# Layers 1 to 3 of a four-layer transformer: PSUM handed out per use, six tiles in one plan, wide scores, layer norm on GpSimd

**Trace summary.** The page is one execution under the profiler, slowest core; times in us unless marked ns, Lnnn a source line. Parts: engine busy times, 40 slices in busy tenths (PEclk is TensorE's granted clock), DMA queues, the critical chain, the costliest instruction groups (busy, mean ns, idle before and its releaser), DMA issues.

```text
span 1918.7 us, 30334 instructions
## 1 busy us (share of the span) xinstructions
PE 1651.8 (86%) x10867; PEld 1432.0 (75%) x10868; DVE 800.2 (42%) x1886; ACT 539.6 (28%) x1061; POOL 499.3 (26%) x893
## 2 busy tenths in 40 slices
PE   7799779937999997978998698899838999999994
PEld 6588659827999995856776476677628999999994
DVE  1546264651122125377467446856661111111113
ACT  2222121212222211333352233345312222222220
POOL 1011001135444423112112101311223444444441
PEclk9799879968999998988797699999658999999997
DMA  9200020058777521000000000000021330241204
GB/s 332 78 21 9 4 81 12 12 167 313 262 259 236 197 93 42 1 1 9 4 1 4 10 1 1 9 4 1 6 94 66 103 132 25 91 155 30 77 17 137
DMA packets 84164, 148.45 MB, mean 77 GB/s; under 512 B 31708, under 2 KB 66979, under 8 KB 77030
## 3 DMA queue, kind: packets, MB, share of 16 engines
q0 software_dynamic: 32256, 98.11, 14.6%
q1 hardware_dynamic: 51814, 49.15, 7.8%
HBM read 237.19 MB, written 32.15 MB: 140 GB/s over the span
## 4 chain that ended last, share of the span: by engine, by line
PE 70%; DVE 15%; issue 6%; DMA 4%; ACT 2%; POOL 1%; DVEq 0%; SPq 0%; POOLq 0%; ACTq 0%
PE ps L1817 15%; PE ps L1568 12%; PE ps L1826 7%; PE ps L1576 6%; PE ps L1702 5%; PE ps L1523 4%; PE ps L1559 3%; PE ps L1691 2%; DVE mx L1283 2%; PE ps L1723 2%; PE ps L1675 2%; PE ps L1459 2%; DVE probs L1280 2%; PE ps L1747 2%; DVE mx L992 1%
## 5 line engine op out<-in xcount | busy, mean ns | idle before, releaser
L1817 PE MATMUL ps<-x_inT,w_in 128*128 128x128 f32 x2560 | 291.4, 277 | 0.2 <-DMA w_in<-w_in,load_now 0.2
L1817 PEld LDWEIGHTS ps<-x_inT,w_in 128*128 128x128 f32 x2560 | 289.3, 193 | 0.8 <-ACT x_inT L715 0.4
L574 POOL TENSOR_SCALAR rstd<-mean_var 128x1 f32<-128x1 f32 x128 | 28.4, 222 | 775.0 <-DVE mean_var L957 774.8
L1568 PE MATMUL ps<-xnT,w_in 128*128 128x128 f32 x1536 | 175.2, 277 | 0.0
L1568 PEld LDWEIGHTS ps<-xnT,w_in 128*128 128x128 f32 x1536 | 173.5, 193 | 0.4
L1380 DVE TENSOR_TENSOR hid<-ps,act 128x512 f32<-128x512 f32 x80 | 55.3, 692 | 279.7 <-ACT act L924 279.7
L781 ACT ACTIVATE probs<-probs 128x616 f32<-128x616 f32 x128 | 90.9, 716 | 187.0 <-DVE probs L1284 105.7
L1459 PE MATMUL ps<-ident,xn 128*128 128x128 f32 x320 | 65.3, 315 | 90.7 <-DVE xn L962 48.9
L1826 PE MATMUL ps<-w_out,hid 128*128 128x256 f32 x640 | 141.5, 380 | 0.0
L715 ACT ACTIVATE xnT<-ps 128x256 f32<-128x256 f32 x208 | 74.2, 386 | 227.7 <-PE ps L1459 198.1
L1523 PE MATMUL ps<-ident,probs 128*128 128x128 f32 (+1 forms) x640 | 113.1, 325 | 26.8 <-DVE probs L1007 11.9
(11 more groups left out here) (254 smaller groups left out, 2629.0 us busy)
## 6 DMA issues: line engine op xcount, KB each, us to landing
sorted_dram<-zeros SPq DMA_DIRECT2D x6, 1024.0 KB, 10.1
xn<-sorted_dram SPq DMA_DIRECT2D x48, 128.0 KB
y_dram<-qT SPq DMA_DIRECT2D x48, 128.0 KB, 3.3
xn_dram<-xn POOLq DMA_DIRECT2D x32, 128.0 KB, 2.0
rows<-y_dram SPq DMA_DIRECT2D x8, 512.0 KB, 8.5
rel_dram<-rel_q SPq DMA_DIRECT2D x2, 1632.0 KB, 5.2
band_dram<-rel_q SPq DMA_DIRECT2D x2, 1264.0 KB, 4.4
x_all<-x SPq DMA_DIRECT2D x2, 1024.0 KB, 9.3
```

The source lines that it names most:

```text
L1568: last = mm(ps[s][:, a, f * P:f * P + P], w[:, kc, f * P:f * P + P], xnT[s][:, kc, :], start=kc == 0, stop=kc == KC - 1)
L1817: last = mm(ps[2 * s + 1 - n][:, a, f * BLK:(f + 1) * BLK], w_in3[s][:, a, kc, at:at + P], x_inT[s][:, kc, :], start=kc == 0, stop=kc == K ...
```

**Timings so far.**

| | us |
|---|---|
| median of 3 runs (1916.33 to 1931.52) | 1927.19 |
| span of the profiled execution | 1918.7 |
| TensorE busy (matmul) | 1651.8 (86%) |
| VectorE busy | 800.2 (42%) |
| ScalarE busy | 539.6 (28%) |
| GpSimd busy | 499.3 (26%) |
| layers 1 to 3, up to the experts of layer 3 | 752 to 1408 |

**Computes.**

```python
# attention of layers 1, 2 (3: no biases, the padding mask in place of the causal one); 16 heads of 16
qh, kh, vh = heads(q @ Wq.T + bq), heads(ctx @ Wk.T + bk), heads(ctx @ Wv.T + bv)
s = where(causal, einsum('bhqd,bhkd->bhqk', qh, kh) / 4, -inf)
x = x + merge(einsum('bhqk,bhkd->bhqd', softmax(s), vh)) @ Wo.T + bo
# FFN of layer 1
x = x + gelu(ln(x) @ U1 @ V1 + b1) @ U2 @ V2 + b2
# FFN of layer 2: per-row int8 of ln(x), per-column int8 of rhs
x = x + (q_lhs @ q_rhs) * lhs_scale * rhs_scale
```

**Patch.** Eight PSUM banks become one tensor: four banks are one unit for a tile's whole scores, the other four are units of one bank each. A new plan covers all 16 tiles with six in flight (no loop over batches), and gives every matmul step a unit and its turn; `bank_full` and `bank_free` count the turns. Scores are eight matmuls of 154 columns, each over a row group of 32 rows (two heads), a group to each bank. Maximum and subtraction are one instruction each over 1232 elements; masking writes a large negative number into PSUM ahead of them. The exponential is one instruction (two before). The value bias is multiplied through the output projection once, added to the output bias, and GpSimd adds the sum to x after the norm; the two bias matmuls of each tile go. GpSimd also does the normalisation itself. The GELU is two instructions of 512 (one of 1024 before). Keys for both batches are laid out once, ahead of the stage.

```diff
+FLOW2 = 6
+WIDE, UNITS = 4, 5
+def plan2():
+    steps = steps2()
...
+                start = max([ended["begin"], engine_free[engine]] + [
+                    ended[a] + (0.06 if steps[number[a]][1] == engine else HOP2) for a in after])
+                if takes:
+                    units = sorted((unit_free[u], u) for u in ((0,) if name in ("s1", "s2", "s3") else range(1, UNITS))
+                                   if unit_free[u] is not None)
...
+                best = min(best or (9e9,), (start, tl, -rest[i], i, time, units[0][1] if units else None))
...
-        ps = [ctx.enter_context(nc.psum_tensor(f"ps{s}", [P, 2, 512], F32)) for s in range(STREAMS)]
+        banks = ctx.enter_context(nc.psum_tensor("banks", [P, 8, 512], F32))
...
 # GpSimd
+            def norm2(k):
...
+                    link(nc.gpsimd.tensor_scalar(rstd[s][:, 1:2], mean_var[s][:, 1:2], EPS, None, ALU.add))
+                    link(nc.gpsimd.tensor_tensor(rstd[s][:, 0:1], rstd[s][:, 1:2], minus_half[:], ALU.pow))
+                    nc.gpsimd.tensor_scalar(xn[s][:], x_all[:, tl, :], mean_var[s][:, 0:1], rstd[s][:, 0:1],
+                                            ALU.subtract, ALU.mult).then_inc(xn2[s].sem, 1)
+            def add_bias(l):
...
+                    nc.gpsimd.tensor_tensor(x_all[:, tl, :], x_all[:, tl, :], bias2[:, l - 1, :], ALU.add)\
+                        .then_inc(biased2[s].sem, 1)
 # VectorE
-            def half2(l, half):
...
-                    for a in range(2):
...
-                        link(nc.vector.tensor_reduce(out=m, in_=src, axis=X, op=ALU.max))
-                        nc.vector.tensor_tensor(dst, src, rep(m, J), ALU.subtract).then_inc(st.p_sub.sem, 1)
+            def soft(l):
...
+                    if l == 3 or tl % TILES == 0:
...
+                        link(nc.vector.copy_predicated(
+                            scores, mask.unsqueeze(1).unsqueeze(1).to_broadcast([P, WIDE, 4, J]),
+                            rep(blocked[:, l // 3:l // 3 + 1].unsqueeze(1).to_broadcast([P, WIDE, 4]), J)))
+                    m = mx[s][:].rearrange("p (t h) -> p t h", t=WIDE)
+                    link(nc.vector.tensor_reduce(out=m, in_=scores, axis=X, op=ALU.max))
+                    nc.vector.tensor_tensor(
+                        probs[s][:, 0:HJ].rearrange("p (c t r j) -> p t c r j", c=KC, t=WIDE, j=J),
+                        scores.rearrange("p t (c r) j -> p t c r j", c=KC),
+                        rep(m.rearrange("p t (c r) -> p t c r", c=KC), J), ALU.subtract).then_inc(freed(f"s{l}", tl), 1)
 # TensorE
-                        mm(ps[s][:, a, 0:QUART], qT[s][D0 * a:D0 * a + D0, half, :],
-                           k_bd[D0 * a:D0 * a + D0, l - 1, half, :], start=True, stop=True).then_inc(st.s_ps.sem, 1)
+            def scores2(l):
...
+                    for c in range(KC):
+                        for g in range(WIDE):
+                            rows = slice(ROWS_T * g, ROWS_T * g + ROWS_T)
+                            last = mm(banks[:, g, 2 * c * J:2 * (c + 1) * J], qT[s][rows, c, :], k_bd[rows, b, l - 1, c, :],
+                                      start=True, stop=True)
...
-                    if l < 3:
-                        mm(ps[s][:, 0, 0:D], ones[:], bo2[l][:], start=True, stop=False)
...
-            with pe.Fori(0, B) as b:
-                for f, s, r in order(STEPS2, own):
-                    f(s, r)
+            for f, tl in order2(PE, own):
+                f(tl)
```

More of the change, by code:

```diff
@@ L91, in plan @@
         chain = []
-        for r in range(ROUNDS):
+        for r in range(rounds):
             for step in steps:
@@ L111, in plan @@
         free[engine] = start + held
[L112 removed]
+        ready[s] = start + time + (HOP1 if time else 0)
         at[s] += 1
@@ L138, with steps2, add @@
 GROUPS = 4
-PASSES = (B, NB0 // STREAMS, B, NB3 // MS3)
+PASSES = (B, NB0 // STREAMS, 1, NB3 // MS3)
 ROWS = NB0 * BLK
 NT = B * TILES
-PLAN = {steps: plan(steps) for steps in (STEPS1, STEPS2)}
+PLAN = {STEPS1: plan(STEPS1, ROUNDS)}
+FLOW2 = 6
+WIDE, UNITS = 4, 5
+PADDED = NCH * P
+ROWS_T = P // 4
+HOP2, TABLE2 = 0.2, 1.3
+def steps2():
+    found, last = [], None
+    def add(name, engine, time, *after, takes=False, empties=None):
+        found.append((name, engine, time, [a for a in after if a], takes, empties))
+        return name
+    for k in range(1, 7):
+        l = (k + 1) // 2
+        stats = add(f"stats{k}", DV, 0.66, last)
+        norm = add(f"norm{k}", PO, 1.5, stats)
+        if k == 4:
+            quant = add("quant", DV, 2.4, norm)
+            turned = add("quantT", PE, 0.15, quant, takes=True)
+            turned = add("quantTc", AC, 0.38, turned, empties="quantT")
+            y = add("qout", PE, 0.25, turned, takes=True)
+            last = add("qres", DV, 0.9, y, empties="qout")
+            continue
+        turned = add(f"xT{k}", PE, 0.23, norm, takes=True)
+        turned = add(f"xTc{k}", AC, 0.39, turned, empties=f"xT{k}")
+        if k == 2:
+            low = add("low", PE, 0.44, turned, takes=True)
+            low = add("lowc", AC, 0.27, low, empties="low")
+            up = [add(f"up{h}", PE, 0.88, low, takes=True) for h in range(2)]
+            up = [add(f"gelu{h}", AC, 0.62, up[h], empties=f"up{h}") for h in range(2)]
+            low = add("low2", PE, 1.76, *up, takes=True)
+            low = add("low2c", AC, 0.27, low, empties="low2")
+            y = add("fout", PE, 0.44, low, takes=True)
+            last = add("fres", DV, 0.42, y, empties="fout")
+        elif k == 6:
+            add("store", PO, 0.1, norm)
+            y = add("gate", PE, 0.15, turned, takes=True)
+            add("logits", DV, 0.16, y, empties="gate")
+        else:
+            bias = add(f"bias{l}", PO, 0.8, norm) if l < 3 else None
+            q = add(f"q{l}", PE, 0.88, turned, takes=True)
+            q = add(f"qc{l}", AC, 0.6 if l < 3 else 0.39, q, empties=f"q{l}")
+            scores = add(f"s{l}", PE, 0.96, q, takes=True)
+            soft = add(f"soft{l}", DV, 2.95 if l < 3 else 4.4, scores, empties=f"s{l}")
+            t = add(f"exp{l}", AC, 1.25, soft)
+            turned = []
+            for g in range(3):
+                t = add(f"t{l}_{g}", PE, (0.44, 0.44, 0.23)[g], t, takes=True)
+                turned.append(t)
+            turned = [add(f"tc{l}_{g}", AC, (0.6, 0.6, 0.39)[g], t, empties=t) for g, t in enumerate(turned)]
+            av = add(f"av{l}", PE, 2.25, *turned, takes=True)
+            att = add(f"att{l}", DV, 0.72, av, empties=f"av{l}")
+            turned = add(f"oT{l}", PE, 0.23, att, takes=True)
+            turned = add(f"oTc{l}", AC, 0.39, turned, empties=f"oT{l}")
+            y = add(f"out{l}", PE, 0.88, turned, takes=True)
+            last = add(f"res{l}", DV, 0.42, y, bias, empties=f"out{l}")
+    return found
@@ new lines, in plan2 @@
+def plan2():
+    steps = steps2()
+    number = {step[0]: i for i, step in enumerate(steps)}
+    rest = [0.0] * len(steps)
+    for i, (_, _, time, after, _, _) in reversed(list(enumerate(steps))):
+        rest[i] += time
+        for a in after:
+            rest[number[a]] = max(rest[number[a]], rest[i] + HOP2)
+    engine_free, loaded_table = dict.fromkeys((PE, AC, DV, PO), 0.0), "exp"
+    unit_free, unit_uses = [0.0] * UNITS, [0] * UNITS
+    slot_free, slot_tiles = [0.0] * FLOW2, [0] * FLOW2
+    flow, bank, lane, turn, done = [], {}, {}, {}, {}
+    waiting = list(range(NT))
+    while waiting or any(len(d) <= len(steps) for d in done.values()):
+        for s in range(FLOW2):
+            if waiting and slot_free[s] is not None:
+                tl = waiting.pop(0)
+                lane[tl], turn[tl], done[tl] = s, slot_tiles[s], {}
+                slot_tiles[s] += 1
+                done[tl]["begin"], slot_free[s] = slot_free[s], None
+        best = None
+        for tl, ended in done.items():
+            if len(ended) > len(steps):
+                continue
+            for i, (name, engine, time, after, takes, _) in enumerate(steps):
+                if name in ended or any(a not in ended for a in after):
+                    continue
+                start = max([ended["begin"], engine_free[engine]] + [
+                    ended[a] + (0.06 if steps[number[a]][1] == engine else HOP2) for a in after])
+                units = []
+                if takes:
+                    units = sorted((unit_free[u], u) for u in ((0,) if name in ("s1", "s2", "s3") else range(1, UNITS))
+                                   if unit_free[u] is not None)
+                    if not units:
+                        continue
+                    start = max(start, units[0][0] + HOP2)
+                if engine == AC and name[:3] in ("exp", "gel") and name[:3] != loaded_table:
+                    time += TABLE2
+                best = min(best or (9e9,), (start, tl, -rest[i], i, time, units[0][1] if units else None))
+        start, tl, _, i, time, unit = best
+        name, engine, _, _, takes, empties = steps[i]
```

(214 more changed lines are left out.)

412 lines of the change are left out of this document (185 added, 227 removed).

**After the run.** Change in run time: -6.5%.

The changed kernel takes 1795.34 us (median of 4 runs, 1792.07 to 1799.2) against 1921.76 us for the kernel before (median of 4, 1913.84 to 1931.52): a ratio of 0.935, 95% interval 0.932 to 0.938, 126 us less. The forecast was 1751 us, 1695 to 1825.

What follows compares the result with a forecast made beforehand. TensorE was taken to bound layers 1 to 3: 422 us of work at clock 0.93 is 454, plus 26 of ramp and stalls 480, against 656; so 1927 - 176 = 1751 us, 8 times in 10 between 1695 and 1825.

Steps and rivals of the forecast that it cites:

- The waits that the forecast named: TensorE's waits in layers 1 to 3, 36.7 us for the normalised tile and 21.7 for score banks, would become shorter.
- TensorE sets the pace: In layers 1 to 3 before, TensorE was taken as the limit, busy for 568.76 of 656 us at clock 0.86.
- The work removed: TensorE work at full clock falls from 489 to about 422 us: halved scores save 48, dropped bias matmuls 19.
- the second ramp: The low stretch between the batches, 41.58 of 60 us busy at clock 0.68, would go; no separate saving given.
- clock and leftover idle time: For TensorE in layers 1 to 3: a clock of about 0.93, and 26 us of ramp and leftover stalls.
- its way to a slower end: Fixed order of 16 tiles misjudges engines, each waits in turn: stage 900 us, end near 2170; slower by over 1%: 0.03.
- The other engines: In layers 1 to 3, VectorE near 310 us and GpSimd perhaps 200, neither taking over as the bound.

**Why the prediction was right, and by 44 us too hopeful.**

**The main cause of the 126 us is the staging: six tiles in flight over all 16 tiles.** With four in flight in the changed kernel, every instruction the same and only the order made anew for it, it took 1896.32 us against 1795.34: 101 us of the gain are gone, though the lighter scores, the one softmax step and the folded biases are all there. With six in flight and the batches kept apart it took 1850.08 us. With both put back it took 1894.29 us, so that all other parts of the change together are worth about 33 us with four tiles in flight (1926.95 for the kernel before in the same comparison; the interval of the ratio, 0.979 to 0.992, makes it 15 to 40 us). Each of these runs has an order of its own, and an order alone moved 22 us, as told below; 101 us are far beyond that. Six tiles in flight with the old steps weren't tried, as the four streams of two banks each fill PSUM, so what staging alone gives to the kernel before is open.

**The waits that the forecast named did become shorter.** It expected six tiles in flight to shorten TensorE's waits for the normalised tile and for the score banks. Inside the stage they went from 36.7 to about 23 us and from 21.7 to 6.7. With four in flight in the changed kernel they are 44 and 13.7 us. This part of the mechanism was right.

**The step that failed was "TensorE sets the pace".** The forecast turned TensorE's work, idle time and clock into time as if each saving counted by itself. TensorE was busy for 87% of the stage before (571.11 of 658.56 us), but it was short of ready work. In the changed kernel with four tiles in flight its work at full clock is 424 us (522.97 x 0.81) against 491 before, yet the stage goes only from 658.6 to 636.4 us: 45 of the 67 us come back, 19 as clock loss (80 to 99 us) and 26 as idle time (87 to 113 us). That comparison has the other parts of the change in it too, the slower norm on GpSimd among them, so it doesn't price the work alone. With two more tiles in flight the same instructions took 538.7 us.

**The work removed was right in sum, in part by luck.** Forecast were 422 us at full clock, 67 less than before; 475.33 x 0.88 = 418 were measured, 73 less. The forecast had the scores halved by four row groups in place of two. Their busy time fell by more than half, from 111.0 to 43.9 us, but only 23 us of the 67 are the row groups: with 64 rows to a group in place of 32, and nothing else put back, it is 67.1 us. At full clock the eight matmuls of 32 rows take 0.81 us and the four of 64 rows 1.31, a factor of 0.62 and not a half. The Trainium skill, "TensorE: Matmul & The Clock Gate", section "Why this matters for your kernels", says that small-K matmuls on distinct row groups run concurrently; these rows agree. The rest of the drop has causes that the forecast didn't name: at full clock two halves of the kernel before take 1.58 us where all four matmuls of 64 rows together take 1.31, and what is left beyond that was not taken apart. And the 23 us of the row groups were worth nothing that could be measured: with the 64 rows the kernel took 1800.58 us, as the time went into what had been idle time and low clock.

**The seam between the batches was a gain, as forecast.** The prediction counted the second ramp among the gains, without a figure. Put back with six in flight it costs 55 us, with TensorE busy for 36.00 of 60 us at a clock of 0.53 around it.

**Two sizes were off: clock and leftover idle time.** Forecast were a clock of 0.93 and 26 us of idle time, 422 / 0.93 + 26 = 480 us. Measured were 0.88 and 63 us: 418 / 0.88 + 63 = 538 us. Neither 0.93 nor 26 was worked out from a row. So the stage came out 58 us too long; the end is off by 44 us, since 6 us came off ahead of the stage and the kernel before took 1921.76 us in the comparison and not the 1927 that the forecast started from. The fixed order accounts for some 22 us: it was planned with 1.5 us for a layer norm on GpSimd that takes 0.31 + 0.58 + 1.27 = 2.16 us on average. With the one constant set to 2.2 the kernel took 1773.35 us (three runs within 1 us of that, one at 1789.82), the same instructions at a clock of 0.91 in place of 0.88. This is in kind what the prediction named as its way to a slower end, a misjudged order, at a small size; that the truer length is what made the order better is likely, but not shown. Another part is the end of the stage, where few tiles are left: in its last 42 us TensorE does 26.91 x 0.56 = 15 us of full-clock work. The forecast allowed 26 us for all ramps and stalls together. The rest was not taken apart.

**The other engines came out near the forecast.** VectorE is busy for 315.83 us (forecast near 310) and GpSimd for 236.84 (about 200); neither is busy enough to bound the stage. Where the normalisation runs made no clear difference: back on VectorE, with the order made anew, the kernel took 1786.95 us, not clearly apart from 1795.34, nor from the 1773.35 of the better planned order with the normalisation on GpSimd.

**What to carry to other kernels.**

A high busy share of an engine doesn't make its work the price: here one was busy for 87% of a stage of 659 us, and with 67 us of its work taken away (the other parts of the change along with it) and four tiles still in flight, the stage was 22 us shorter; with two more tiles in flight it was a further 98 us shorter. Count what is ready to run when an engine idles or its clock falls, and try more independent chains before making steps cheaper; in this kernel, banks handed out per use made room for them. A fixed order across engines depends on its table of durations: one entry set from 1.5 to 2.2 us, near what the trace shows, gave another order that was 22 us faster, so it pays to fill the table from a trace of the new code.

**What the runs showed of the hardware.**

- The normalisation of 128x256 fp32 takes 1237 ns (median and minimum of 96 in the changed kernel) on GpSimd and 411 (median of 128 in the kernel before) on VectorE, three times as much. The Trainium skill, "GPSIMD Engine Reference", section "4.1 Engine selection", calls one-input elementwise work on GpSimd roughly line-rate; this instruction, with one tensor and two values per partition as inputs, differs from that, and the measurement decides. VectorE's statistics of 128x256 show no slowdown beside it: a mean of 424 ns before and 419 after, with GpSimd busy for 17% and 44% of the stage.
- The granted clock moved with the order alone: the same instructions ran at 0.88 over the stage in one order and at 0.91 in the other, and at 0.81 with four tiles in flight. It lay between the two levels, 1.2 and 2.4 GHz, and lower in stretches in which TensorE idled more: at 1.00 where it was busy for 93.30 of 100 us, at 0.53 where it was busy for 36.00 of 60. In such stretches the stall was paid for twice, as idle time and as clock.
- With the heavier scores of 64 rows the mean clock of the stage was higher, 0.92 against 0.88, in a stage of nearly the same length (535 and 539 us). In all four runs of that kernel the mean clock of the whole program was above that of all four of the changed kernel (0.915 to 0.923 against 0.909 to 0.912). So work added to TensorE where it wasn't the limit cost no time.
